# Gated delta rule layer on 8 cores: decays from broadcast rows instead of a TensorE product, and the lower corner of the 64-row inverses from a VectorE transpose

## The edit

Decays: the setup computes the sums of g up to each token as rows (a TensorE product with the mask), copies them to SBUF and writes them to DRAM; TensorE also turns them to columns, from which, with the logarithm of beta, comes a column table. For every item one DMA broadcasts its 8 rows of 128 to all partitions, GpSimd sets what lies below the diagonal to -1e30 in one select, and ScalarE takes eight exponentials with the column as bias. The decays so hold beta as well, and the scalars of `systems`, `products` and `values` change with them: `systems` works on both heads at once, `products` reads the scores from PSUM and no longer needs a masked copy, and `values` is one copy for both heads.

Inverses: the lower corner of the 64-row inverses was a product of its own on TensorE (`t21_done`) with a copy by ScalarE; now VectorE transposes the upper corner's PSUM result.

The lists of `slot` and `tail` of all engines, SyncE's too, are in another order (about 1,900 of the diff's lines).

```diff
@@ DMA (SyncE)
+            for t in range(HALVES):
+                sp.wait_ge(S["rows_copied"], 1)
+                for c in range(NC):
+                    sp.dma_start(g_scr[t * KH:(t + 1) * KH, :].rearrange("k (h c i) -> c (k h) i", h=2, c=NC)[c],
+                                 g_rows[c * VH:(c + 1) * VH, t, :]).then_inc(S["rows_out"], 16)
+            sp.wait_ge(S["rows_out"], HALVES * NC * 16)
+            sp.wait_ge(S["ht_psum"], HALVES * KD)
+            def load_rows(a):
+                need(sp, S["d_ready"], a.n * NU)
+                row = a.half * KH + a.k
+                sp.dma_start(gm[:, :, :].rearrange("p u i -> p (u i)"),
+                             g_scr[row:row + 1, :].to_broadcast([P, NU * C])).then_inc(S["rows_in"], 16)
@@ GpSimd
-            def masked_g(a, h):
-                need(pool, S["ht_psum"], 2 * KD)
-                need(pool, S["d_done"], (a.n - 1) * 2 + h + 1)
-                for c in range(NC):
-                    pool.tensor_scalar(gm[:, unit(h, c), :], mask_incl[:, :], scalar_of(a, G_, c, h), 1.0,
-                                       ALU.mult, ALU.mult).then_inc(S["gm_ready"], 1)
+            def mask_rows(a):
+                pool.affine_select(out=gm[:, :, :], in_=gm[:, :, :], compare_op=ALU.is_ge, fill=LOG_MIN,
+                                   base=0, pattern=[[0, NU], [1, C]], channel_multiplier=-1
+                                   )._wait_ge(S["rows_in"], a.n * 16 + 16).then_inc(S["rows_masked"], 1)
@@ ScalarE
-            def decay(a, h):
-                need(act, S["lt_ready"], a.n * NU)
-                need(act, S["pt_ready"], a.f * 2)
-                act.activation(dec[:, h * NC:(h + 1) * NC, :], PB[h][:, :].rearrange("p (c i) -> p c i", c=NC), ACT.Exp
-                               )._wait_ge(S["d_done"], a.n * 2 + h + 1).then_inc(S["d_ready"], 1)
+            def decay(a, h, lo, hi):
+                need(act, S["lt_ready"], a.n * NC)
+                need(act, S["pt_ready"], a.f * NC)
+                for c in range(lo, hi):
+                    u = unit(h, c)
+                    act.activation(dec[:, u, :], gm[:, u, :], ACT.Exp, bias=scalar_of(a, LOG_COL, c, h)
+                                   )._wait_ge(S["rows_masked"], a.n + 1).then_inc(S["d_ready"], 1)
-            def lower64(d):
-                act.activation(t64[BL:64, :, 0:BL], blocks_of(J, slice(BL, 64)), ACT.Copy)._wait_ge(S["t21_done"], d.n + 1).then_inc(S["t21_ready"], 1)
@@ ScalarE, values
-                for h in range(2):
-                    e = NAA + h * NC + j
-                    act.activation(us[:, h, :], X[:, (2 + h) * P:(3 + h) * P], ACT.Copy, scale=sca[c.r][:, e:e + 1]
-                                   )._wait_ge(S["w_done"], c.n * NC + j + 1).then_inc(S["u_ready"], 1)
+                act.activation(us[:, :, :], X[:, 2 * P:4 * P].rearrange("p (h i) -> p h i", h=2), ACT.Copy
+                               )._wait_ge(S["w_done"], c.n * NC + j + 1).then_inc(S["u_ready"], 1)
@@ VectorE
-            def mask_kq(s):
-                dve.tensor_tensor(kqm[:, :, :], PB[1][:, :].rearrange("p (c i) -> p c i", c=NC),
-                                  mask_incl[:, :].unsqueeze(1).to_broadcast([P, NC, C]), ALU.mult
-                                  )._wait_ge(S["kq_done"], s.f + 1).then_inc(S["kqm_ready"], 1)
-                for c in range(lo, hi):
-                    u, e = unit(h, c), NAA + h * NC + c
-                    dve.scalar_tensor_tensor(out=lt[s.l][:, u, :], in0=kkm[:, c, :], scalar=sca[s.r][:, e:e + 1],
-                                             in1=dec[:, u, :], op0=ALU.mult, op1=ALU.mult).then_inc(S["lt_ready"], 1)
+                dve.scalar_tensor_tensor(out=both(lt[s.l], c), in0=kkm[:, c, :].unsqueeze(1).to_broadcast([P, 2, C]),
+                                         scalar=nrk2[:, c:c + 1], in1=both(dec, c), op0=ALU.mult, op1=ALU.mult
+                                         )._wait_ge(S["kkm_ready"], n + 1).then_inc(S["lt_ready"], 1)
-                us_ = slice(h * NC, (h + 1) * NC)
-                dve.tensor_tensor(pt[s.r][:, us_, :], kqm[:, :, :], dec[:, us_, :], ALU.mult
-                                  )._wait_ge(S["kqm_ready"], s.f + 1).then_inc(S["pt_ready"], 1)
+                dve.scalar_tensor_tensor(out=both(pt[s.r], c),
+                                         in0=PB[1][:, c * C:(c + 1) * C].unsqueeze(1).to_broadcast([P, 2, C]),
+                                         scalar=nrk2[:, c:c + 1], in1=both(dec, c), op0=ALU.mult, op1=ALU.mult
+                                         )._wait_ge(S["kq_done"], s.f + 1).then_inc(S["pt_ready"], 1)
+            def lower64(d):
+                need(dve, S["q2_done"], d.n)
+                dve.transpose(t64[BL:64, :, 0:BL], J[0:BL, 0:NU * BL])._wait_ge(S["m12_ready"], d.n * 2 + 1).then_inc(S["t21_ready"], 1)
@@ TensorE
-            def decay(a, h):
-                pe.wait_ge(S["gm_ready"], a.n * NU + (h + 1) * NC)
-                mm(PB[h][:, :], mask_after[:, :], gm[:, h * NC:(h + 1) * NC, :].rearrange("p c i -> p (c i)"),
-                   start=True, stop=True)._wait_ge(S["conv_start"], a.part(2 + h)).then_inc(S["d_done"], 1)
@@ TensorE, end of make64
-                for u in range(NU):
-                    last = mm(J[BL:64, u * BL:(u + 1) * BL], minv_d[BL:64, u, BL:64], q1s[BL:64, u, :], start=True, stop=True)
-                last.then_inc(S["t21_done"], 1)
@@ TensorE, setup
+            for t in range(HALVES):
+                last = mm(X[:, t * C:(t + 1) * C], table[:, LOG_COL, t * NC:(t + 1) * NC, :].rearrange("p c h -> p (c h)"),
+                          mask_incl[:, :], start=True, stop=True)
+            last.then_inc(S["cum_rows"], 1)
+            pe.wait_ge(S["rows_copied"], 1)
+            for t in range(HALVES):
+                last = pe.transpose(J[:, t * P:(t + 1) * P], g_rows[:, t, :], ident[:, :])
+            last.then_inc(S["cum_cols"], 1)
```

More of the change, by code:

```diff
@@ L192, in adaln_block @@
         vs = [vs_all[:, r, :, :] for r in range(RING)]
-        sca = [sb(f"sca{r}", [P, 8 * NC]) for r in range(RING)]
+        sca = [sb(f"sca{r}", [P, 6 * NC]) for r in range(RING)]
         lt = [sb(f"lt{l}", [P, NU, C]) for l in range(3)]
@@ L291, in full @@
             return item is not None and item.full
-        i23, i24, i25, i26, i27, i28, i29, i30, i31 = (Item(n) for n in range(23, ITEMS))
+        i23, i24, i25, i26, i27, i28, i29, i30, i31 = (Item(n) for n in (23, 24, 25, 26, 27, 28, 29, 30, 31))
         def unit(h, c):
@@ L565, in slot @@
             def slot(p, f, p1, f1, p2, f2, p3, f3, f4):
+                if f4 is not None:
+                    gated(f4, 0)
+                    scaled(f4, 0)
+                    gated(f4, 1)
+                    norm(f4, 2)
+                    scaled(f4, 1)
+                    gates(f4, 1)
+                if p1 is not None:
+                    head(p1)
+                if f4 is not None:
+                    gated(f4, 2)
+                    scaled(f4, 2)
+                if f2 is not None:
+                    key_norms(f2)
+                    start_solver(f2)
+                if f2 is not None and f2.n + 1 < ITEMS:
+                    mask_rows(Item(f2.n + 1))
+                if f4 is not None:
+                    norm(f4, 3)
                 if f2 is not None:
@@ L998, in slot @@
                 if p is not None:
+                    first_tap(p, 1)
+                    decay(p, 0, 2, 4)
+                    decay(p, 1, 0, 2)
                     first_tap(p, 2)
@@ L1011, in slot @@
                 if p is not None:
-                    for e in range(0, 2):
-                        decay(p, e)
+                    first_tap(p, 3)
+                    decay(p, 1, 2, 4)
                 if f3 is not None:
                     flush(f3, 3)
-                if p is not None:
-                    tanh(p, 2)
                 if f2 is not None:
+                    rest_values(f2, 0)
+                    values(f2, 0)
                     decayed_q(f2, 0)
@@ new lines, in slot @@
+                if f2 is not None:
+                    o_square(f2, 1, 0)
+                if p1 is not None:
+                    diagonal64(p1, 0)
+                if f2 is not None:
+                    o_square(f2, 1, 1)
+                if p1 is not None:
+                    diagonal64(p1, 1)
+                if f is not None:
+                    raw_rows(f, 0)
+                if f2 is not None:
+                    rest_values(f2, 2)
+                if f is not None:
+                    first_tap(f, 0)
+                    decay(f, 0, 0, 2)
+                    raw_rows(f, 1)
@@ new lines, in slot @@
+                if f2 is not None:
+                    values(f2, 2)
+                if p1 is not None:
+                    coupling32(p1)
+                if f is not None:
+                    first_tap(f, 1)
+                if f2 is not None:
+                    decayed_q(f2, 2)
+                    gates(f2, 1)
+                if f is not None:
```

(240 more changed lines are left out.)

1245 lines of the change are left out of this document (504 added, 741 removed).

## What the kernel has to compute

```python
# one adaLN block: x (4, 1024, 256); 16 key heads, 32 value heads, head width 128
h = layernorm(x) * (1 + ca) + sa
mixed = silu(causal_conv4(h @ W_qkv)); z = h @ W_z; b = h @ W_b; a = h @ W_a
beta = sigmoid(b);  g = -exp(A_log) * softplus(a + dt_bias)
q = l2norm(q) / sqrt(128);  k = l2norm(k)
for t in tokens:                       # per value head
    state = state * exp(g_t)
    delta = beta_t * (v_t - k_t @ state)
    state = state + outer(k_t, delta)
    out_t = q_t @ state
x = x + ga * ((rmsnorm(out) * gamma * sigmoid(z)) @ W_out)
x = x + gb * ffn(layernorm(x) * (1 + cb) + sb)
```

## Baseline

| | before |
|---|---|
| time, median of 3 runs | 1090.34 us (1082.01 to 1092.93) |
| profiled execution, its time | 1091.41 us |
| profiled execution, span of its slowest core | 1089.8 us |
| spans of the 8 cores | 1067.3 to 1089.8 us, granted clock 0.981 to 0.951 |
| TensorE busy | 1012.8 us, 93% |
| VectorE busy | 819.9 us, 75% |
| ScalarE busy | 751.0 us, 69% |
| GpSimd busy | 465.3 us, 43% |
| mean busy share of the DMA queue of the program | 20.8%, 48.66 MB |

### One profiled run, no edit

The page is one execution under the profiler, slowest core; times in us unless marked ns, Lnnn a source line. Parts: engine busy times, 40 slices in busy tenths (PEclk is TensorE's granted clock), DMA queues, the critical chain, the costliest instruction groups (busy, mean ns, idle before and its releaser), DMA issues.

```text
span 1089.8 us, 34322 instructions; the slowest of 8 cores (1067.3 to 1089.8 us)
## 1 busy us (share of the span) xinstructions
PE 1012.8 (93%) x11406; PEld 729.3 (67%) x11406; DVE 819.9 (75%) x2511; ACT 751.0 (69%) x2297; POOL 465.3 (43%) x826
## 2 busy tenths in 40 slices
PE   4678999999999999999999999999999999989697
PEld 4434677767767776767676767677676766767445
DVE  2488877687888887888878888978888888873331
ACT  1566677776878777877878787878777777856310
POOL 2252425345363736364544545463626365333400
PEclk9888888888999999999999999999999999999989
DMA  4012212113122222212131313131221211224000
GB/s 149 21 28 48 60 39 49 39 20 79 22 55 40 58 41 58 43 33 61 18 79 21 79 21 80 22 76 24 56 40 32 68 33 37 45 42 149 1 0 20
DMA packets 179646, 51.38 MB, mean 47 GB/s; under 512 B 172144, under 2 KB 172400, under 8 KB 179088
## 3 DMA queue, kind: packets, MB, share of 16 engines
q1 hardware_dynamic: 179328, 48.66, 20.8%
q10 hardware_dynamic: 144, 0.52, 0.1%
HBM read 38.01 MB, written 6.95 MB: 41 GB/s over the span
## 4 chain that ended last, share of the span: by engine, by line
PE 78%; POOL 8%; issue 5%; DVE 3%; ACT 3%; DMA 2%; POOLq 0%; SPq 0%; DVEq 0%; ACTq 0%
PE pb L2045 17%; POOL gm L501 6%; PE v_ L2109 5%; PE x_ L2241 5%; PE y L2125 5%; PE x_ L2229 5%; PE x_ L2205 5%; PE pb L2053 3%; PE pb L2097 3%; PE pb L2074 3%; PE q_ L2215 2%; PE q_ L2249 2%; PE j_ L2149 2%; PE j_ L2186 2%; PE j_ L2194 2%
## 5 line engine op out<-in xcount | busy, mean ns | idle before, releaser
L1383 DVE SCALAR_TENSOR_TENSOR cv_th<-raw,conv_par,cv_th 128x512 f32<-128x512 f32 x336 | 249.3, 747 | 16.0 <-ACT cv_th L766 14.8
L2045 PE MATMUL pb<-ht,wa 128*128 128x512 f32 (+1 forms) x512 | 239.7, 577 | 3.1 <-ACT vs L809 3.1
L501 POOL TENSOR_SCALAR gm<-mask_incl,table 128x128 f32<-128x128 f32 x256 | 153.1, 615 | 42.3 <-PE pb L2053 42.3
L2045 PEld LDWEIGHTS pb<-ht,wa 128*128 128x128 f32 x512 | 92.1, 200 | 47.0 <-issue 40.5
L1497 DVE SCALAR_TENSOR_TENSOR states<-states,table,x_ 128x128 f32<-128x128 f32 x224 | 67.3, 340 | 72.9 <-PE x_ L2241 72.1
L553 POOL TENSOR_SCALAR ssq<-ssq 128x2 f32<-128x2 f32 x64 | 17.5, 274 | 237.3 <-ACT squares_o L881 235.5
L867 ACT ACTIVATE us_end<-x_,sca 128x128 f32<-128x128 f32 x256 | 80.4, 368 | 52.1 <-PE x_ L2229 50.6
L1449 DVE TENSOR_TENSOR solve_tmp<-blocks,tinv 64x15 f32<-64x15 f32 (+7 forms) x480 | 104.1, 217 | 8.7 <-DMA blocks<-l_scratch 1.6
L1452 DVE TENSOR_TENSOR tinv<-tinv,solve_tmp 64x15 f32<-64x15 f32 (+7 forms) x480 | 106.0, 221 | 4.9
L762 ACT ACTIVATE raw<-pb 128x512 f32<-128x512 f32 x112 | 66.7, 595 | 40.5 <-PE pb L2045 39.9
L511 POOL TENSOR_TENSOR sca<-ss,plus_half 128x4 f32<-128x4 f32 x32 | 32.7, 1022 | 144.3 <-DVE ss L1409 144.3
(11 more groups left out here) (186 smaller groups left out, 2194.8 us busy)
## 6 DMA issues: line engine op xcount, KB each, us to landing
wa<-w_qkv SPq DMA_DIRECT2D x32, 512.0 KB, 4.6
wc<-w_c SPq DMA_DIRECT2D x16, 512.0 KB, 4.1
l_scratch<-lt SPq DMA_DIRECT2D x128, 32.0 KB, 1.7
t16t<-t_scratch SPq DMA_DIRECT2D x32, 128.0 KB, 2.4
minv<-turned SPq DMA_DIRECT2D x128, 32.0 KB, 2.0
blocks<-l_scratch SPq DMA_DIRECT2D x64, 32.0 KB, 2.2
t_scratch<-tinv SPq DMA_DIRECT2D x64, 32.0 KB, 1.9
cv_th<-w_gu SPq DMA_DIRECT2D x1, 2048.0 KB, 11.8
```

What stands on the lines that cost most here:

```text
L501: pool.tensor_scalar(gm[:, unit(h, c), :], mask_incl[:, :], scalar_of(a, G_, c, h), 1.0, ALU.mult, ALU.mult).then_inc(S["gm_ready"], 1)
L1383: dve.scalar_tensor_tensor(out=cv[:, i, :], in0=raw[:, i, TAIL - j:TAIL - j + TOK], scalar=conv_par[:, a.k, i, j:j + 1], in1=cv[:, i, :], ...
L2045: last = mm(PB[i % 2][:, 0:tokens.stop - tokens.start], wa[a.p][:, k, i * P:(i + 1) * P], ht[a.half][:, k, tokens], start=(k == 0), stop=( ...
```

## On the chip

The edit saved 6.3% of the run time.

The changed kernel takes 1019.13 us (median of 4 runs, 1016.44 to 1033.74) against 1086.17 us before (4 runs): a ratio of 0.937, 95% interval 0.929 to 0.945, so 68 us less. The ratio leaves out the changed kernel's run of 1033.74 us, in which two cores had a granted clock of 0.94, but keeps two runs before of 1090.34 and 1092.93 us; against the other two, 1081.17 and 1082.01 us, it is 0.941, or 63 us.

The account below looks back on a forecast made before the run. The prediction took TensorE to bound the kernel where the change acts, busy 315.95 of 325 us, and summed 1090 - 58 - 10 - 7 + 4 + 12 = 1031 us, with a range of 1010 to 1060 us.

Parts of the forecast that it names:

- The decay product: TensorE's product that makes the decays, four instructions for each of 32 items: removing it saves 1.8 us each, 58 us in all.
- The corner: Eight lower-corner 32x32 products on TensorE, sixteen instructions at 20 ns: removing them saves 0.33 us an item, 10 us.
- Waits and setup: Three terms outside the removed products: 7 us saved waiting for GpSimd, against 4 us more setup and 12 us new waits.
- my 4 us: Added time in the setup, set against the gain: about 4 us more.
- The 12 us of new waits: New waits set against the gain, about 12 us, since VectorE and ScalarE come nearer to TensorE.
- 7 for GpSimd's rows: The decay product's 13.0 us wait for GpSimd's masked rows: half counted as saved, 7 us, other waits taking the rest.
- what leaves TensorE leaves the time: TensorE bounds the kernel, so work removed there should shorten the time if other engines can follow a shorter period.
- the strongest way to a slower kernel: One broadcast-row buffer, loaded, masked, read eight times: 4.5 us TensorE idle per item, 144 us, giving about 1163 us.
- Busy time: Other engines after the change: VectorE a little below 820 us, ScalarE near 780 us, all under 80% of the new span.

## Afterwards

### Why the prediction was right, and where its steps were not

I forecast 1031 us with a range of 1010 to 1060 us; the kernel takes 1019.13 us. Way and size are right. The main cause is the one that I named: TensorE sets the pace of the changed kernel, and the change takes two kinds of product off it. When both were put back into the changed kernel, with the new order and the new source of the decays left as they are, it took 1068.5 us, 0.989 of the time before against 0.937 without them. That is 56 of the 68 us (51 of 63, for which see the clock below). That the sum came so close is in part luck: its terms for the products were 12 to 17 us too large, and its terms for waits and setup 21 us too low, and the two errors cancel. The terms one by one:

- **The decay product, counted at 58 us, is worth 35 to 40.** With two unused 512-column products per item put back the changed kernel took 1052.9 us. Part of the 58 was never on the path: between 120 and 840 us the changed kernel has 13.7 us of TensorE idle time, and 6.4 us with these products. Where the rest went is not shown.
- **The corner, counted at 10 us, is worth 16.** It was mis-sized: I counted 20 ns an instruction, 0.33 us an item, and putting it back on top of the unused products costs 0.015 of 1081 us, 0.5 us an item. That edit also moves a copy to ScalarE, so not all of it need be TensorE's.
- **Waits and setup, counted together at 9 us of loss, are 12 us of gain.** This is what is left after both kinds of product: with them in, the changed kernel takes 1068.5 us against 1081.4 for the one before in the same comparison, a ratio of 0.989. The setup cost more than my 4 us: the first wide copy of a projection starts 10 us later, since ScalarE stands 13.01 us before exponentials whose rows go through DRAM. The 12 us of new waits that I set against the gain did not come. From 300 to 625 us VectorE rose to 93% busy, and TensorE's idle time fell from 9.1 us to 3.4. If the setup's 10 us last to the end, waits and order gave back about 22 us, which is an estimate, where I had 7 for GpSimd's rows. A run bears on that 7: the kernel before with three quarters of GpSimd's row operations left out, and all of TensorE's work kept, took 1053.0 us, 28 us less. The row operations held the kernel back by more than the 13.0 us of waits that TensorE's rows show.
- **The step that failed is that what leaves TensorE leaves the time as long as the other engines have room.** In the kernel before they had room, and it did not hold: with only the decay product narrowed from 512 to 8 columns that kernel took 1088.6 us, 1.010 of its time. TensorE came early to a wait for GpSimd's masked rows, stood 2.15 us where it had stood 1.04, and then ran at 0.50 of its clock. With three quarters of GpSimd's row operations left out as well it took 1055.2 us, against 1053.0 us with the product at full width, so the product was worth nothing there either. From 120 to 840 us TensorE stood idle for 18.7 us with the narrow product against 4.1 with the full one, and its granted clock was 0.98 against 1.00; 9.8 us of the idle time are 12 waits for ScalarE's exponential to free the PSUM bank into which the products of the keys go next. The changed kernel has neither the row operations nor the trip of the decays through that bank, and in it the product's time counts. That this is why is my reading: no run took away the bank's trip, or changed the order of the lists, alone.
- **What I named as the strongest way to a slower kernel did not happen.** One buffer holds the broadcast rows, and I priced a full turn of loading, masking and reading at 4.5 us an item. ScalarE waited for masked rows only twice, 13.8 us in all, nearly all of it in the setup.
- **Busy time.** VectorE: I said a little below 820 us, it is 818.7, or 81% of the new span where I had said under 80. ScalarE: I said near 780, it is 754.5. The exponentials explain 6 us of that: they rose by 50 us, where eight of 368 ns for two of 602 ns make 56. I had given no number for the copies that go; the corner copy was 12.0 us, and the value copies fell from 40.6 to 25.4. The rest is not resolved.
- **The clock.** In the profiled execution before, four cores had a granted clock of 0.81 to 0.83 from 120 to 260 us, with TensorE busy all the time on the slowest, and spans of 1084.8 to 1089.8 us; the other four had 0.99 to 1.00 there, and spans of 1067.3 to 1072.8 us. After, it is 0.99 to 1.00 on all cores there. My sum had no term for it. This execution took 1091.41 us; of the four timed runs before two took 1090.34 and 1092.93 us and two 1081.17 and 1082.01, and in three later comparisons the same kernel had medians of 1081.4, 1079.9 and 1082.3 us. So about 5 of the 68 us come from this clock and not from the change. They sit in the decay product's 40 us, which is a difference between two comparisons, and not in the 12 us above, which come from one. That the two longer runs had the same clock as the profiled one is inferred, and no run here shows why four cores had it.

How much the new order is worth alone stays open. The changed operations in the old lists took 1264.6 us, but 110.8 us of that are TensorE's waits for a transpose whose place in VectorE's list was mine. Against a large gain from order by itself stands a pair with the same work on TensorE: the new lists with all the old products took 1068.5 us, and the old lists with a quarter of GpSimd's row operations 1053.0 us.

### What to carry to other kernels

When an engine is 97% busy, as TensorE was here, its work is a fair first price, but look at what it waits for at the place where the work is removed: an operation that only hides a wait is worth nothing until the wait goes too. On TensorE the wait can also cost clock: behind the 2.15 us of waiting above, the rows of the clock add up to about 1.7 us lost, which is an estimate. Test a saving by putting the work back into the new kernel as well as by taking it out of the old one; here the first gave 35 to 40 us and the second none. And look for data that passes from TensorE through a PSUM bank to ScalarE when TensorE needs that bank next: in the run with a quarter of the row operations and the narrow product, TensorE stood still for 0.82 us behind it although ScalarE was only about 80% busy.

### What the runs showed of the hardware that was not expected

GpSimd's small operations cost mostly by the piece, and by what VectorE does beside them. In the setup, with VectorE idle, eight of 128x128 took 2.82 us (0.35 each). In the steady stretch eight took 5.88 us (0.73 each) beside VectorE operations mostly of 512 columns, which take about 0.7 us; four took 1.55 us (0.39 each) where VectorE's operations beside them took 0.2 to 0.4 us. With 8 columns instead of 128 the eight still took 5.63 us. One select over 128x1024 takes 1.10 us. From the timelines of the kernel before:

```profile
40.20 2.82 POOL L501 TENSOR_SCALAR gm<-mask_incl,table 128x128 f32<-128x128 f32 x8
...
430.32 1.55 POOL L501 TENSOR_SCALAR gm<-mask_incl,table 128x128 f32<-128x128 f32 x4
...
471.34 5.88 POOL L501 TENSOR_SCALAR gm<-mask_incl,table 128x128 f32<-128x128 f32 x8
```

The Trainium skill says, in "SBUF — State Buffer", section "Who interferes with whom", that a VectorE instruction with two inputs in SBUF contends with a GpSimd instruction that reads SBUF. These rows agree: the width hardly matters and the neighbour does. No run here took VectorE's instructions away to show it.

The clock of TensorE fell after an idle stretch of 2.15 us, and, in the kernel before with a quarter of GpSimd's row operations and the narrow product, to 0.50 after one of 0.82 us that followed a few small products. In the kernel before itself, whose longest wait for GpSimd's rows between 300 and 800 us was 1.0 us, it stayed at 1.00 from 300 to 840 us. So the length of a gap alone doesn't tell whether it is harmless: look at the granted clock right behind it.
